# Cross attention's output weights: from four row-wise products per head to three split passes with the tokens in columns

### Which function is being tuned?

```python
q = q * DH ** (-0.5)
sim = jnp.einsum('bhid,bhjd->bhij', q, k)
attn = jax.nn.softmax(sim, axis=-1)
out = jnp.einsum('bhij,bhjd->bhid', attn, v)
out = out.transpose(0, 2, 1, 3).reshape(b, -1, INNER)
return out @ Wo + bo
```

### What was edited?

`project` stays for the causal attention of the second layer. For cross attention `x_project` takes its place: the weights stand still and the 512 tokens stream, in three passes of high and low halves (`mm3`), so the sum of a batch's 8 heads has the tokens in columns. At the end of a batch ScalarE copies the sum to `xo`, TensorE turns it back with four transposes, and VectorE adds it to x. ScalarE writes the high half of `uT` (as the copy that it made before), VectorE the low half (`weighted_lo`); `X_V` is split in the same way. The pieces of `X_LATE` and `F_ITEMS` behind the sum move by one place, and F_gate of batch 0 comes to stand in iteration 13, behind F_main.

```diff
 X_LATE = {
-    4: [("keys", "X", 1)], 5: [("limits",)], 6: [("E_kv",)], 7: [("X_bias",)], 13: [("F_main",)],
-    8: [("x_add", "X", 0)], 9: [("stats", "F", 0)], 10: [("hat", "F", 0)], 11: [("turnx", "F", 0)],
-    12: [("split", "F", 0), ("F_gate", 0)], 14: [("F_split", 0, 0)], 15: [("F_split", 0, 1), ("F_bias", 0)]}
+    4: [("keys", "X", 1)], 5: [("limits",)], 6: [("E_kv",)], 7: [("X_bias",)], 13: [("F_main",), ("split", "F", 0), ("F_gate", 0)],
+    8: [("x_copy", 0)], 9: [("x_add", "X", 0)], 10: [("stats", "F", 0)], 11: [("hat", "F", 0)], 12: [("turnx", "F", 0)], 14: [("F_split", 0, 0)], 15: [("F_split", 0, 1), ("F_bias", 0)]}
...
 F_ITEMS = [
-    ("x_add", "X", 1), ("stats", "F", 1), ("chunk", 3), ("hat", "F", 1), ("chunk", 4), ("chunk", 5),
-    ("turnx", "F", 1), ("chunk", 6), ("split", "F", 1), ("F_gate", 1), *chunks(7, 10), ("F_split", 1, 0),
-    *chunks(10, 12), ("F_out", 0), ("stats", "D", 0), *chunks(12, 14), ("hat", "D", 0), ("F_split", 1, 1),
+    ("x_copy", 1), ("chunk", 3), ("x_add", "X", 1), ("stats", "F", 1), ("chunk", 4), ("hat", "F", 1), *chunks(5, 7),
+    ("turnx", "F", 1), ("chunk", 7), ("split", "F", 1), ("F_gate", 1), *chunks(8, 11), ("F_split", 1, 0),
+    ("chunk", 11), ("F_out", 0), ("stats", "D", 0), *chunks(12, 14), ("hat", "D", 0), ("F_split", 1, 1),
...
+            def x_copy(b):
+                act.wait_ge(o_mm, H * (b + 1))
+                a.copy(xo[b][:], bank[X_W]).then_inc(xo_s, 1)
...
-                a.copy(uT[hd.p][:], bank[X_U if hd.kind == "X" else D_U]).then_inc(u_ready, 1)
+                if hd.kind == "X":
+                    a.copy(u_hi[hd.p][:], bank[X_U]).then_inc(u_ready, 1)
+                else:
+                    a.copy(uT[hd.p][:], bank[D_U]).then_inc(u_ready, 1)
...
-                v.tensor_tensor(x[b][:], tiled(bank[X_W]), x[b][:], ALU.add).then_inc(x_written[b], 1)
+                v.tensor_tensor(x[b][:], tiled(bank[XO_BANK[b]]), x[b][:], ALU.add).then_inc(x_written[b], 1)
+
+            def x_values(i):
+                dve.wait_ge(w_v, 2 * i + 1)
+                v.tensor_tensor(flat(X_V_lo[:, 4 * i:4 * i + 4, :]), bank[X_W], flat(X_V_hi[:, 4 * i:4 * i + 4, :]),
+                                ALU.subtract).then_inc(w_v, 1)
+
+            def weighted_lo(gh):
+                dve.wait_ge(u_ready, 2 * gh + 1)
+                if gh >= 2:
+                    dve.wait_ge(o_mm, gh - 1)
+                v.tensor_tensor(u_lo[gh % 2][:], bank[X_U], u_hi[gh % 2][:], ALU.subtract).then_inc(u_ready, 1)
...
             for gh in range(HEADS):
                 more = gh + 1 < HEADS
+                if gh:
+                    weighted_lo(gh - 1)
                 x_turned_lo(gh, 0)
...
+            def x_project(gh):
+                hd = Head(gh)
+                pe.wait_ge(u_ready, 2 * gh + 2)
+                if hd.h == 0 and hd.b:
+                    pe.wait_ge(xo_s, 1)
+                mm3(bank[X_W], X_V_hi[:, hd.h, :], X_V_lo[:, hd.h, :], u_hi[hd.p][:], u_lo[hd.p][:], hd.h == 0,
+                    hd.h == H - 1).then_inc(o_mm, 1)
+
+            def x_rows(kind, b):
+                if kind == "X":
+                    pe.wait_ge(xo_s, 2 * b + 1)
+                    for i in range(NT):
+                        last = nc.tensor.transpose(tile_of(XO_BANK[b], i), xo[b][:, i * P:(i + 1) * P], ident)
+                    last.then_inc(xo_s, 1)
...
-                elif gh == 11:
+                elif gh == 9:
+                    pe.wait_ge(x_written[0], W_X)
+                elif gh == 12:
                     pe.wait_ge(ln_xT, ln_index("F", 0) + 1)
-                elif gh == 12:
+                elif gh == 13:
                     pe.wait_ge(f_pick, 1)
```

More of the change, by code:

```diff
@@ L213, in build @@
         c_rstd, c_hat = sb("c_rstd", [C, B]), sb("c_hat", [C, B, P])
-        X_A, X_V = (at(n, [P, H, P], W_AT + i * 2 * KB2) for i, n in enumerate(("X_A", "X_V")))
+        X_A = at("X_A", [P, H, P], W_AT)
+        X_V_hi, X_V_lo = at("X_V_hi", [P, H, P], W_AT + 2 * KB2, F32R), at("X_V_lo", [P, H, P], XW_AT, F32R)
         X_r0, X_bias = sb("X_r0", [P, H]), sb("X_bias", [P, P])
@@ L229, in build @@
         pT = [at(f"pT{k}", [P, S], PT_AT + 2 * k * KB2) for k in range(NT)]
+        u_hi = [at(f"u_hi{p}", [P, S], EXP_AT + (6 + p) * KB2, F32R) for p in range(2)]
+        u_lo = [at(f"u_lo{p}", [P, S], Q_AT + p * KB2, F32R) for p in range(2)]
         uT = [sb(f"uT{p}", [P, S]) for p in range(2)]
+        xo = uT
         d_done = sb("d_done", [P, B])
@@ L287, in build @@
                    "E1": 6, "M1": 6}
+        XO_BANK = (X_L, X_U)
         TOK_BANK, GATE_BANK, K_BANK, V_BANK, LATE_BANK = (X_U, X_L), (X_L, 5), (7, 3), (5, 3), (3, 6)
@@ L334, in build @@
         m_w2_ld = sem("m_w2_ld")
+        xo_s = sem("xo")
         w2_hi_s, w2_ready = sem("w2_hi"), sem("w2_ready")
@@ L778, in x_values @@
                 act.wait_ge(w_v_mm, i + 1)
-                a.copy(flat(X_V[:, 4 * i:4 * i + 4, :]), bank[X_W]).then_inc(w_v, 1)
-            do = {"turnx": turnx, "tokens": tokens, "keys": x_keys, "X_values": x_values, "F_gate": f_gate, "hidden": f_gelu, "chunk": lambda n: f_gelu(n + 2),
+                a.copy(flat(X_V_hi[:, 4 * i:4 * i + 4, :]), bank[X_W]).then_inc(w_v, 1)
+            def x_copy(b):
+                act.wait_ge(o_mm, H * (b + 1))
+                a.copy(xo[b][:], bank[X_W]).then_inc(xo_s, 1)
+            do = {"turnx": turnx, "tokens": tokens, "keys": x_keys, "X_values": x_values, "x_copy": x_copy, "F_gate": f_gate, "hidden": f_gelu, "chunk": lambda n: f_gelu(n + 2),
                   "E_q": e_q_piece, "E_exp": e_exp_piece, "E_t": e_t_piece,
@@ L1127, in x_add @@
                 bias, _ = W_OF[kind]
-                dve.wait_ge(o_mm, H * (b + 1))
+                dve.wait_ge(xo_s, 2 * b + 2)
                 dve.wait_ge(x_written[b], bias)
-                v.tensor_tensor(x[b][:], tiled(bank[X_W]), x[b][:], ALU.add).then_inc(x_written[b], 1)
+                v.tensor_tensor(x[b][:], tiled(bank[XO_BANK[b]]), x[b][:], ALU.add).then_inc(x_written[b], 1)
[8 more added lines that the diff above has]
+                v.tensor_tensor(u_lo[gh % 2][:], bank[X_U], u_hi[gh % 2][:], ALU.subtract).then_inc(u_ready, 1)
             def d_add(gh):
@@ L1331, in _ @@
             tokens(0)
-            do["limits"] = limits_and_alpha
+            x_values(0)
+            do["limits"], do["X_values"] = limits_and_alpha, x_values
             for gh in range(HEADS):
                 more = gh + 1 < HEADS
+                if gh:
+                    weighted_lo(gh - 1)
                 x_turned_lo(gh, 0)
@@ L1354, in _ @@
                     x_query_lo(gh + 2)
+            weighted_lo(HEADS - 1)
             def high_half(n):
@@ L1585, in x_values @@
                 if i:
-                    pe.wait_ge(w_v, 1)
+                    pe.wait_ge(w_v, 2)
                 for h in range(4 * i, 4 * i + 4):
@@ L1681, in x_weigh @@
                     if gh:
-                        pe.wait_ge(u_ready, gh)
+                        pe.wait_ge(u_ready, 2 * gh)
                 pe.wait_ge(pT_hi_s, hd.c0 + k + 1)
@@ L1705, in d_weigh @@
                     pe.wait_ge(d_v_ready, hd.b + 1)
-                    pe.wait_ge(u_ready, gh)
+                    pe.wait_ge(u_ready, HEADS + gh)
                 pe.wait_ge(pT_dve if k % 2 else pT_act, 2 * (gh - HEADS) + k // 2 + 1)
@@ L1709, in d_weigh @@
                    k == NT - 1).then_inc(v_mm, 1)
+            def x_project(gh):
[11 more added lines that the diff above has]
+                    last.then_inc(xo_s, 1)
             def project(gh):
                 hd = Head(gh)
[L1714 to L1720, removed]
+                pe.wait_ge(u_ready, HEADS + gh + 1)
+                if gh > HEADS:
+                    pe.wait_ge(d_added, gh - HEADS)
                 for i in range(NT):
-                    last = mm(tile_of(bk, i), uT[hd.p][:, i * P:(i + 1) * P], w[:, hd.h, :],
-                              i == 0 and (hd.kind == "D" or hd.h == 0), hd.kind == "D" or hd.h == H - 1)
+                    last = mm(tile_of(D_W_BANK, i), uT[hd.p][:, i * P:(i + 1) * P], D_Wo[:, hd.h, :], i == 0)
                 last.then_inc(o_mm, 1)
+            do["x_add"] = x_rows
             def a_keys(b, half):
@@ L1846, in _ @@
                     if gh == 1:
-                        pe.wait_ge(w_v, 2)
-                    project(gh - 1)
+                        pe.wait_ge(w_v, 4)
+                    x_project(gh - 1)
                 follow(do, X_LATE.get(gh, []))
@@ L1875, in _ @@
             follow(do, X_FILL[4])
-            project(HEADS - 1)
+            x_project(HEADS - 1)
             pe.wait_ge(ld["D_W"], 3 * 16)
```

### Where does the old version spend its time?

The page is one execution under the profiler, slowest core; times in us unless marked ns, Lnnn a source line. Parts: engine busy times, 40 slices in busy tenths (PEclk is TensorE's granted clock), DMA queues, the critical chain, the costliest instruction groups (busy, mean ns, idle before and its releaser), DMA issues.

```text
span 504.8 us, 8872 instructions
## 1 busy us (share of the span) xinstructions
PE 490.2 (97%) x3026; PEld 409.5 (81%) x3026; DVE 350.2 (69%) x905; ACT 294.0 (58%) x617; POOL 185.8 (37%) x249
## 2 busy tenths in 40 slices
PE   8999999999999999999999999999989999998997
PEld 4888888888888889788887777777768889886885
DVE  5577867776788786733737676685896523777997
ACT  2446666655666666546455554656536547376773
POOL 4234333333544336512533442544540242530221
PEclk9999999999999999999999999999999999998999
DMA  7900000000000030003600000000000000003200
GB/s 217 314 28 1 3 0 2 1 1 1 1 0 2 2 91 4 1 1 90 174 0 1 23 21 23 7 16 22 21 1 2 2 0 1 1 0 107 63 21 22
DMA packets 18770, 16.28 MB, mean 32 GB/s; under 512 B 3068, under 2 KB 14622, under 8 KB 18726
## 3 DMA queue, kind: packets, MB, share of 16 engines
q1 hardware_dynamic: 18725, 15.71, 11.1%
HBM read 15.17 MB, written 0.54 MB: 31 GB/s over the span
## 4 chain that ended last, share of the span: by engine, by line
PE 79%; DVE 12%; ACT 5%; issue 3%; POOL 1%; ACTq 0%; DVEq 0%; POOLq 0%
PE psum L1466 68%; PE psum L1651 6%; PE psum L1697 3%; DVE pT_lo L1197 3%; DVE neg_max L1174 2%; DVE xhat L958 1%; ACT pT_hi L852 1%; PE psum L1477 1%; ACT probs L843 1%; DVE e_on L1057 1%; DVE bn L947 0%; DVE e_og L1061 0%; ACT h_full L735 0%; DVE x L1142 0%; PE psum L1566 0%
## 5 line engine op out<-in xcount | busy, mean ns | idle before, releaser
L843 ACT ACTIVATE probs<-psum,neg_max 128x592 f32<-128x592 f32 (+4 forms) x128 | 82.3, 643 | 86.1 <-DVE neg_max L1174 85.9
L1174 DVE TENSOR_REDUCE neg_max<-psum 128x1 f32<-128x592 f32 (+4 forms) x128 | 80.0, 626 | 37.8 <-PE psum L1466 37.3
L534 POOL TENSOR_SCALAR probs<-probs,rdenom 128x589 f32<-128x589 f32 x64 | 49.0, 766 | 93.3 <-DVE rdenom L1191 93.3
L1466 PE MATMUL psum<-k_hi,q_hi 128*128 128x296 f32 (+1 forms) x192 | 70.7, 368 | 2.0 <-ACT probs L843 1.7
L1197 DVE TENSOR_TENSOR pT_lo<-psum,pT_hi 128x512 fp32r<-128x512 f32 (+1 forms) x80 | 53.1, 681 | 25.8 <-ACT pT_hi L852 25.5
L735 ACT ACTIVATE h_full<-psum,M_b 128x512 f32<-128x512 f32 x64 | 43.7, 689 | 32.7 <-PE psum L1466 26.9
L1466 PE MATMUL psum<-k_hi,q_lo 128*128 128x296 f32 (+1 forms) x192 | 59.1, 308 | 0.0
L1466 PE MATMUL psum<-k_lo,q_hi 128*128 128x296 f32 (+1 forms) x192 | 58.8, 306 | 0.0
L1466 PE MATMUL psum<-z_hi,w_hi 128*128 128x512 f32 x120 | 55.4, 462 | 0.6 <-issue 0.2
L852 ACT CAST pT_hi<-psum 128x512 fp32r<-128x512 f32 (+1 forms) x80 | 45.1, 585 | 9.4 <-PE psum L1651 9.4
L1466 PE MATMUL psum<-pT,values 128*128 128x128 f32 (+3 forms) x128 | 48.0, 457 | 0.0
(11 more groups left out here) (265 smaller groups left out, 1074.2 us busy)
## 6 DMA issues: line engine op xcount, KB each, us to landing
M_w<-M_w_dram SPq DMA_DIRECT2D x8, 256.0 KB, 2.7
g_bc<-g_rows SPq DMA_DIRECT2D x8, 256.0 KB, 3.3
F_W1e<-F_W1e_dram SPq DMA_DIRECT2D x4, 256.0 KB, 2.7
F_W2e<-F_W2e_dram SPq DMA_DIRECT2D x4, 256.0 KB, 3.0
x<-x_dram SPq DMA_DIRECT2D x2, 256.0 KB, 3.0
X_WqT<-X_WqT_dram SPq DMA_DIRECT2D x1, 512.0 KB, 7.4
X_WkT<-X_WkvT_dram SPq DMA_DIRECT2D x1, 512.0 KB, 8.2
X_WvT<-X_WkvT_dram SPq DMA_DIRECT2D x1, 512.0 KB, 5.4
```

Source lines behind the costliest of these rows:

```text
L534: g.tensor_scalar(probs[hd.p][:, i, 0:S + C], probs[hd.p][:, i, 0:S + C], rdenom[:, hd.p, i:i + 1], 1.0, ALU.mult, ALU.mult).then_inc(prob ...
L843: a.activation(dst, src, ACT.Exp, bias=neg_max[:, hd.p, i:i + 1], accum_out=sums[:, hd.p, i:i + 1]).then_inc(exp_done, 1)
L1174: v.tensor_reduce(neg_max[:, hd.p, i:i + 1], scores, axes, ALU.max, negate=True).then_inc(max_ready, 1)
L1466: return nc.tensor.matmul(out, lhsT, rhs, start=start, stop=stop, skip_group_check=True)
```

### What were the times without the change?

| what | value |
|---|---|
| time, median of 3 runs | 506.45 us (505.48 to 506.53) |
| the profiled execution: time, span | 506.61 us, 504.8 us |
| TensorE busy (PE) | 490.2 us, 97% |
| VectorE busy (DVE) | 350.2 us, 69% |
| ScalarE busy (ACT) | 294.0 us, 58% |
| GpSimd busy (POOL) | 185.8 us, 37% |
| chain that ended last | PE 79%, DVE 12%, ACT 5%, issue 3% |
| granted TensorE clock | 0.992 of full speed |

### What happened to the run time?

| | kernel before | changed kernel |
|---|---|---|
| median | 505.71 us (504.13 to 508.56, 13 runs) | 510.46 us (508.21 to 514.43, 13 runs) |
| profiled execution, span | 504.8 us | 508.7 us |
| TensorE busy | 490.2 us | 489.3 us |
| VectorE busy | 350.2 us | 362.7 us |
| ScalarE busy | 294.0 us | 294.9 us |

A forecast was written before the change was run, and what follows sets the result against it. TensorE was taken to bound most cross attention heads, except where VectorE or ScalarE ends last. Terms: 2.3 - 0.9 - 0.4 - 0.8 = 0.2 us gained, little more at best: 506.1 us, range 504.4 to 507.7 us.

The forecast's parts named there:

- The projection gains 0.22 us a head, of which two thirds count, 2.3 us.: Cross attention heads, TensorE: projection falls from 0.91 to 0.69 us, 3.5 us in 16 heads, two thirds counted, 2.3 us.
- The transposes cost 0.9 us.: TensorE, each batch: four added transposes take 0.44 us, 0.9 us in all.
- The low half of u costs nothing.: VectorE, each head: a 0.65 us subtraction falls into its 1.07 us wait for ScalarE before the first pT_lo, cost nothing.
- The low halves of X_V cost 0.4 us.: VectorE, first heads: two more subtractions split X_V where VectorE has other late work, cost 0.4 us.
- The gate behind F_main costs 0.8 us.: Iteration 13: batch 0's gate product waits about 1.5 us for GpSimd's mean; counted 0.8 us, as VectorE would hold part anyway.
- Nothing is lost in the feed-forward stage.: Feed-forward stage: the prediction's sum has no term for it, so no loss was counted there.
- The forecast's own way to slower: Each head loses 0.1 us on VectorE through u's low half, gate wait costs 1.5 us: 508.0 us; slower by over 0.2%: 0.25.

### Why was the prediction wrong?

The forecast was 506.1 us, no change; measured were 510.46 us, 4.75 us above the kernel before and outside the range of 504.4 to 507.7. The main cause is not the projection but what was put around it. In three places other engines' queues made TensorE wait: net of what the projection gave, that is about 3.0 us at equal clock. Its clock also fell in more runs, about 1.7 us. The three places are the first head (1.21 us), the iteration that took the gate of batch 0 (1.93 us without the clock) and the feed-forward stage (1.79 us). With those three places mended, and the three passes and their low halves kept, the kernel took 505.96 us where the kernel before took 505.84.

- *The projection gains 0.22 us a head, of which two thirds count, 2.3 us.* The mechanism and the size a head were right, the share too large. Counted from the first product until TensorE is back in its regular step, one pass behind the projection, the stretch took 1.12 us before and 0.92 after, 0.20 us less. But iterations 1 to 7, where nothing else differs, came only 0.59 us nearer, 0.08 us a head and not the 0.15 that two thirds would give. In iterations 3 and 5 TensorE spent the gain waiting, 0.47 us for the tokens' low half where it had waited 0.28, and 0.72 us for ScalarE's exponentials where it had waited 0.53; with iteration 1 they gained nothing. Iterations 1 to 11 together came 0.99 us nearer, with other pieces moved among them.
- *The transposes cost 0.9 us.* 0.44 us each time stood in the chain of the changed kernel too. What the sum left out is what waits behind them (below).
- *The low half of u costs nothing.* Right: it took 0.69 us a head in the gap, only the last head's product started some 0.1 us late for it, and the kernel with the three places mended carries it at no loss.
- *The low halves of X_V cost 0.4 us.* Mis-sized: 1.21 us. To the subtraction's 0.69 us comes a wait of 0.52 us for ScalarE's cast, in a queue whose next work, the row maxima of head 1, TensorE needs.
- *The gate behind F_main costs 0.8 us.* The place and the wait (1.65 us measured, about 1.5 foretold) were right. The cost was larger: iteration 12 became 0.61 us shorter and iteration 13 3.50 us longer. With the gate moved alone, in the kernel before, and no fall of the clock, the two came to 1.05 us net, near the 0.8. I had z split on VectorE at its usual pace, but beside GpSimd's split z_hi took 1.19 us, and 1.50 us with the gate put first, instead of 0.42. So putting the gate ahead of F_main only exchanged the wait for one of 1.25 us for VectorE, and iteration 13 took 12.69 us; with F_main in iteration 12 it took 11.61 us. 1.57 us of iteration 13 were the clock (14.23 us with the fall, 12.66 without).
- *Nothing is lost in the feed-forward stage.* This step failed outright; the sum has no term for it. I had only moved the pieces of batch 1 by one place. But the addition to x now waits for a copy and four transposes, the choice of the experts and so their DMA are 1.9 us later, VectorE's in-order queue stands there, and the xhat of the next attention is 1.79 us late. Before, TensorE came to it when it had been ready for less than 0.1 us, so there was no slack. With VectorE's wait for that DMA put behind the normalisation 1.46 us came back.
- *The clock.* Not in the prediction. TensorE stopped 1.65 us at 192 us and its clock was 0.50 from 195 to 197; with the same stop it fell in one more profiled execution and stayed at 1.00 in two. Grouped by their mean clock, the runs put about 3.0 us on the waits and 1.7 us on more falls. The steps of the trace without the clock's 1.57 us and without the spread at its start and end, 1.21 - 0.99 - 0.61 + 1.93 - 0.18 + 1.79, make 3.15 us, close to that.

The forecast's own way to slower, 508.0 us, named the wait for the gate but also a loss in every head, which was not there; its terms, 1.6 us for the heads and 0.7 us more for the gate on 506.1, would have made 508.4.

With the same stop of some 1.5 us in iteration 13 the clock fell in two profiled executions and stayed at 1.00 in two; the 22 products that open the kernel took 6.93 us in the profiled execution before and 7.55 us after. On such openings the Trainium skill, "TensorE: Matmul & The Clock Gate", Part 1, says that the number of slow products at the start of one and the same kernel is "run-variable"; the trace agrees: TensorE shows 4 of these products in a microsecond up to 5 us in the kernel before and up to 6 us in the changed one, and more of them behind.

### What carries over to other kernels?

Where one engine is over 95% busy, a change that takes work from it is worth what its products start earlier. Read that from product to product, past the first pass of the next group, which can itself take longer or shorter. Then look at each iteration for what arrives: where another engine ends last, the gain turns into a longer wait. Then follow each piece that is moved by one place through every in-order queue: a queue that stands at a DMA or at a cast passes its delay to whatever is behind it, and a meeting point without a wait may have no slack. A stop of TensorE of 1.5 us can cost as much again in clock, so judge such a change on many runs, grouped by their clock.

### What did the runs show of the hardware?

- VectorE's cast z_hi, from SBUF to SBUF, 128x512, took 0.42 us alone and 1.19, 1.20 and 1.50 us beside GpSimd's float32 split of F_main's weights. F_W2e's scaling took 1.30 us beside GpSimd's split and 0.48 us in a place where only its last half ran beside it. In each of these slow cases VectorE's instruction ended 0.28 or 0.29 us behind the end of the GpSimd instruction beside it (193.34 and 193.05 us in the changed kernel), so its length is the rest of GpSimd's and some 0.3 us more. The pT_lo subtraction, which reads one input from PSUM, kept its 1.29 us for two beside the same split. The Trainium skill, "GPSIMD Engine Reference", Specifications, has GpSimd's SBUF interfaces shared with VectorE, with contention for some of VectorE's instructions; the trace agrees for these.
- The granted clock fell to 0.50 for over 3 us behind stops of TensorE of 1.65, 1.67 and 1.87 us, and not behind others of 1.46 and 1.67 us in iteration 13. Behind one and the same stop of 1.63 or 1.64 us for xhat, near 380 us, it fell in two of the eight profiled executions. In iteration 13 the fall cost 1.57 us (14.23 against 12.66 us).
- The opening 22 products, the same in all kernels, took between 6.93 us (before) and 7.80 us (with the gate put ahead of F_main). That spread of 0.87 us between executions is nothing of the change, and a comparison of two single spans would take it for an effect.
